# The gated hidden product of a macaron block, kept in the up projection's PSUM bank instead of an SBUF tile

### What does this kernel compute?

```python
x = x + 0.5 * ffn(layernorm(x));  x = x + attn(layernorm(x));  x = x + 0.5 * ffn(layernorm(x))

# ffn, for all hidden columns at once; combine is 0 outside the token's top 2 experts
h = silu(x @ w_gate) * (x @ w_up)
out = (h * combine) @ w_down                 # the shared expert has sigmoid(x @ shared_gate) there

# attn, 16 heads of 8
KVc = cumsum(K[:, :, None] * V[:, None, :]);  Y = Q . KVc;  Y = ((Lm @ Lm.T) Y) @ Wc.T
```

### What does the change do?

The product is written over the up projection in its PSUM bank, and the tile `h32` (four buffers of 128 x 512 in SBUF) is gone. ScalarE reads the bank for `hh`, and VectorE reads it again for `hl`. The bank is in use until `hl` of its block has been taken, so TensorE waits for `hl` of block n-2, and no longer for `h` of block n-2, before up of block n.

```diff
-        sg, cs, sc, h32 = (sb(n, [P, BUFS, TOK]) for n in ("sg", "cs", "sc", "h32"))
+        sg, cs, sc = (sb(n, [P, BUFS, TOK]) for n in ("sg", "cs", "sc"))
...
# ScalarE, rest()
-                    nc.scalar.activation(hh[0:w, b % BUFS], h32[0:w, b % BUFS], ACT.Copy).then_inc(s_hh, 1)
+                    nc.scalar.activation(hh[0:w, b % BUFS], pu[par][0:w, :], ACT.Copy).then_inc(s_hh, 1)
...
# VectorE, start() and main()
-                    nc.vector.tensor_tensor(hl[0:w, b % BUFS], h32[0:w, b % BUFS],
+                    nc.vector.tensor_tensor(hl[0:w, b % BUFS], pu[par][0:w, :],
                                             hh[0:w, b % BUFS].bitcast(F32), ALU.subtract).then_inc(s_hlo, 1)
...
-                    nc.vector.tensor_tensor(h32[0:w, b % BUFS], pu[par][0:w, :], sc[0:w, b % BUFS],
+                    nc.vector.tensor_tensor(pu[par][0:w, :], pu[par][0:w, :], sc[0:w, b % BUFS],
                                             ALU.mult).then_inc(s_h, 1)
...
# TensorE, up()
                 if not isinstance(n, int) or n >= 2:
-                    pe.wait_ge(s_h, n - 1)
+                    pe.wait_ge(s_hlo, n - 1)
```

More of the change, by code:

```diff
@@ L575, in rest @@
                 if before := block_of(i, steady, slot - 1):
-                    _, _, b, n, w, _ = before
+                    _, _, b, n, w, par = before
                     act.wait_ge(s_h, n + 1)
```

### Where does the old version spend its time?

How to read it: one execution, slowest core, us unless ns; L and a number is a source line. 1 busy time by engine, 2 the same in 40 slices (tenths; PEclk the granted TensorE clock), 3 DMA queues, 4 the chain that set the end, 5 groups by cost and what they waited for, 6 DMA issues and landing times. The chain is left out here.

```text
span 701.0 us, 9032 instructions
## 1 busy us (share of the span) xinstructions
PE 589.9 (84%) x2394; PEld 417.0 (59%) x2394; DVE 598.7 (85%) x1224; ACT 347.2 (50%) x633; POOL 373.7 (53%) x299
## 2 busy tenths in 40 slices
PE   2888778987899888988899888988899888976796
PEld 1675336754666556755676556755576656632574
DVE  4677878999899998899889998899889987887874
ACT  3755214743565445754556435753556444620473
POOL 4545243556644765556644666556735655524452
PEclk9999898999999999999999999999999999988997
DMA  6000000000000000000000000000000000000000
GB/s 208 15 1 0 16 1 1 0 17 0 16 0 1 15 16 0 2 15 0 15 0 0 15 15 0 0 15 0 15 0 0 1 15 2 0 1 0 0 16 15
DMA packets 11325, 7.91 MB, mean 11 GB/s; under 512 B 704, under 2 KB 10912, under 8 KB 11296
## 3 DMA queue, kind: packets, MB, share of 16 engines
q1 hardware_dynamic: 10864, 6.80, 3.1%
q10 hardware_dynamic: 432, 0.78, 0.3%
HBM read 5.48 MB, written 2.10 MB: 11 GB/s over the span
## 5 line engine op out<-in xcount | busy, mean ns | idle before, releaser
L478 POOL TENSOR_TENSOR sc<-sg,cs 128x512 f32<-128x512 f32 x128 | 171.0, 1337 | 143.6 <-ACT cs L571 133.1
L787 DVE TENSOR_TENSOR hl<-h,hh 128x512 fp32r<-128x512 f32 (+1 forms) x176 | 156.1, 887 | 30.5 <-ACT hh L580 29.9
L580 ACT ACTIVATE hh<-h 128x512 fp32r<-128x512 f32 (+1 forms) x176 | 111.0, 631 | 128.6 <-DVE h L796 127.6
L568 ACT ACTIVATE sg<-pg 128x512 f32<-128x512 f32 (+1 forms) x176 | 105.0, 597 | 95.6 <-PE pg L866 94.5
L461 POOL TENSOR_TENSOR prod<-cum,qT 128x512 f32<-128x512 f32 x64 | 96.3, 1505 | 100.6 <-DVE cum L778 84.3
L796 DVE TENSOR_TENSOR h<-pu,sc 128x512 f32<-128x512 f32 (+1 forms) x176 | 119.6, 680 | 6.9 <-POOL sc L478 6.7
L778 DVE TENSOR_TENSOR_SCAN cum<-ones,kv 128x512 f32<-128x512 f32 x64 | 119.5, 1867 | 4.7
L988 PE MATMUL py<-hh,wd_h 128*128 128x512 f32 (+1 forms) x176 | 86.8, 493 | 29.6 <-DVE hl L787 29.6
L478 POOL TENSOR_TENSOR sc<-sg,cs_shared 128x512 f32<-128x512 f32 (+1 forms) x48 | 64.2, 1337 | 58.9 <-ACT sg L568 35.0
L968 PE MATMUL pa<-prod,mix 128*128 128x512 f32 x128 | 68.8, 627 | 16.4 <-POOL prod L461 16.3
L571 ACT ACTIVATE cs<-pc 128x512 f32<-128x512 f32 x128 | 75.9, 593 | 0.6 <-PE pc L1013 0.6
(11 more groups left out here) (146 smaller groups left out, 931.0 us busy)
## 6 DMA issues: line engine op xcount, KB each, us to landing
x_next<-in_x SPq DMA_DIRECT2D x8, 256.0 KB, 2.7
out<-x_out SPq DMA_DIRECT2D x8, 256.0 KB, 2.3
cst<-in_const SPq DMA_DIRECT2D x1, 904.0 KB, 8.2
wg_s<-in_wg SPq DMA_DIRECT2D x1, 688.0 KB, 5.0
wu_s<-in_wu ACTq DMA_DIRECT2D x1, 688.0 KB, 8.5
wd_s<-in_wd SPq DMA_DIRECT2D x1, 640.0 KB, 9.7
cst<-in_const ACTq DMA_DIRECT2D x1, 64.0 KB, 2.9
wq_s<-in_wq SPq DMA_DIRECT2D x1, 64.0 KB, 5.1
```

The source lines that it names most:

```text
L478: nc.gpsimd.tensor_tensor(sc[0:w, b % BUFS], sg[0:w, b % BUFS], spread_in(b)[0:w], ALU.mult).then_inc(s_sc, 1)
L568: nc.scalar.activation(sg[0:w, b % BUFS], pg[0:w, :], ACT.Silu).then_inc(s_sg, 1)
L580: nc.scalar.activation(hh[0:w, b % BUFS], h32[0:w, b % BUFS], ACT.Copy).then_inc(s_hh, 1)
L787: nc.vector.tensor_tensor(hl[0:w, b % BUFS], h32[0:w, b % BUFS], hh[0:w, b % BUFS].bitcast(F32), ALU.subtract).then_inc(s_hlo, 1)
```

### How fast was the old version?

| | |
|---|---|
| time, median of 3 runs (lowest to highest) | 706.11 us (703.88 to 707.45) |
| span of the profiled execution | 701.0 us |
| TensorE matmul busy | 589.9 us (84%) |
| VectorE busy | 598.7 us (85%) |
| ScalarE busy | 347.2 us (50%) |
| GpSimd busy | 373.7 us (53%) |
| mean granted TensorE clock | 0.973 of full speed |

### What was predicted before the run?

VectorE (busy about 92% of the middle stretch, slightly ahead) and TensorE were taken to bound the kernel together. A 36 us gain and 32 us of added waiting sum to -4 us: 702 us, 8 times in 10 between 684 and 724.

### What happened to the run time?

Slower: a run takes 4.6% more time than it did.

The changed kernel takes 738.29 us (736.13 to 738.98), the kernel before 706.09 us: ratio 1.0455, 95% interval 1.0424 to 1.0485. It is 32 us slower. The profiled execution spans 737.2 us, against 701.0 before, at a mean granted TensorE clock of 0.967 against 0.973.

What follows compares the result with a forecast made beforehand.

Steps and rivals of the forecast that it cites:

- `hl` at the duration of `h`, which has one input in PSUM, 36 us less on VectorE: On VectorE, hl was to fall from 887 to 680 ns with its input in the bank: 176 x 0.207 = 36 us.
- GpSimd's product 0.2 us shorter in each attention slot: On GpSimd, prod (1.65 us) was to shorten by 0.2 us in each of 56 attention slots: 11 us.
- A gain of 36 us in all: Whole kernel: 25 of VectorE's 36 us counted, as TensorE leads in part, with 11 us from prod: 36 us.
- Attention slots hide the later up: In attention slots the later up was to hide behind GpSimd's prod and sc, which the scan awaits anyway.
- Four places a unit at about 1 us, 32 us: Up late at transposes, keys and values, last mixing matmuls: four places a unit, 8 x 4 x 1 = 32 us added.
- The strongest way to be slower: Later up costs 1 us in eight places a unit: 64 us lost against 36, 734 us; half that excess, 720.

### Why was the prediction wrong?

The main cause of the slowdown is the wait that the change moved, not where the product is kept. Up of block n must now wait until `hl` (the rest half of the hidden product) of block n-2 has been taken from the bank. The side steps that stand behind up in TensorE's program (transposes, keys and values, the mixing matmuls of the attention) wait as well: in slot 15 the transposes began 0.21 us after `hl` had begun, and now begin 1.53 us after it. VectorE then waits for them. With that wait put alone into the kernel before, and the product still in SBUF, it took 765.0 us instead of 706.9: 58 us. The move of the data gives 27 us of it back, and 738.3 us is left. In the changed kernel with up put behind the side steps and the down projection, which waits for the same `hl` anyway, the time was 682.7 us.

The prediction was 702 us, 36 less than measured: the cost of the later up was put at 32 us and measured 58, and the gain was put at 36 us and, behind the later up, measured 27. Point by point:

- **`hl` at the duration of `h`, which has one input in PSUM, 36 us less on VectorE: right.** It went from 887 to 677 ns, 37 us. The Trainium skill, "SBUF — State Buffer", section "Who interferes with whom", says that a VectorE instruction with two SBUF inputs contends with a GpSimd instruction that reads SBUF, and that one with at most one SBUF input, outside the modes that use two ports, does not. The trace agrees: in two kernels with up last that differ in where the product is kept, `hl` took 928 and 676 ns and the attention's product on GpSimd (prod) 1,513 and 1,279 ns; the longest `hl` was 1.75 us with both inputs in SBUF and 0.69 with one in PSUM. No run separated the `hl` read from ScalarE's, which also became shorter (631 to 599 ns for the rounded half).
- **GpSimd's product 0.2 us shorter in each attention slot: right.** Its mean fell from 1,505 to 1,279 ns. What this alone is worth in the kernel's time (I had said 11 us) no run shows.
- **A gain of 36 us in all: right when the wait is free, 9 us too high as it stands in the sum.** It was 38 us with up last (721.0 to 682.7) and 27 us behind the late wait (765.0 to 738.3). An estimated 5 us of the 27 is not the data's move at all, but a lower TensorE clock that came in five units of the one profile and in two of the other. That the gain shrinks because VectorE idles more behind the late wait, so that a shorter step partly lengthens an idle time, is my reading and not tested.
- **Attention slots hide the later up: right, except the first.** In the changed kernel VectorE waited 33 us in total before the product of keys and values (kv), yet the stretch from slot 20 to slot 3 became 0.8 us shorter, and with the late wait alone it was as long as before (25.6 against 25.8 us): the scan behind kv had stood waiting for GpSimd anyway. The first kv of a unit, in slot 18, has nothing to hide behind. With the late wait in the attention slots alone the kernel took 724.4 us, 17 us more, and in the iteration compared all of the loss, 2.6 us, arose there: 1.3 us of waiting and 1.4 of lower clock.
- **Four places a unit at about 1 us, 32 us: this is the step that failed.** The mechanism was the right one, and even its size at the place I looked at (1.2 us forecast at the transposes of the attention's input, 1.27 measured), but I priced a sample of places as if it were all of them, and left out what the new idle time does to TensorE's clock. The wait alone cost 58 us, or 9 us in an iteration: 3 us at the mixing matmuls, about 1.3 at each of the two operand transposes, 1.1 at the values, 0.4 at the logits, 0.3 at the first kv, and 1.8 in small steps between slots 9 and 15. The mixing matmuls alone cost three of my places. Before the change up had run at the start of slot 3, and `hl` came almost 3 us later; after TensorE had stood for it, the six matmuls took 4.43 us, with a granted clock of 0.51 over 2.5 us of them, where they take 2.74 at full clock. That is 1.7 of the 3 us.
- **The strongest way to be slower** (1 us in eight places a unit, 64 us lost against 36 gained, 734 us) came within 5 us of the measured time. That is partly luck: the loss was 58 and not 64, the gain 27 and not 36, and the two errors cancel in part; nor was it 1 us in each place, but 0.3 to 3. Still it was much the better sum, and I let my range end at 724. The trace of before had the evidence: by its weight loads TensorE waited 65 us in total for `hl` before the down projection. Such a wait says that `hl` comes after up and the side steps of the same slot, so that a wait moved in front of up delays all that stands between the two.

### What carries over to other kernels?

When a buffer's release moves to a later reader, list in the producer's program order everything that stands behind the new wait, and look up for each item who wants it next; the wait itself may be free while what is queued behind it is not. Then ask whether the producer can be issued behind another instruction that needs the same event: here that turned 32 us of loss into 24 us of gain. The order is not free by itself: without the product in PSUM it made the kernel 14 us slower. The Trainium skill, "PSUM — Partial Sum Buffer", section "Summary: rules for kernel authors", advises to evacuate promptly, because the memory is small. This case shows another reason: a bank held until a second reader cost 58 us, with no access made slower.

### What did the runs show of the hardware that was not expected?

- A VectorE scan that waits for GpSimd counts as busy. It took 1.22 us with GpSimd idle, and 2.17 us where it began 0.2 us after GpSimd's `sc`, ending 1.1 us after it. Its mean went from 1,867 to 1,444 ns in the changed kernel, 27 us of VectorE's "busy" time that I read as waiting. An engine that seems about 92% busy had more room than that, and part of a new wait in front of such a step costs nothing.
- TensorE's granted clock fell to its lower level after some waits and not after others of the same length. With the late wait in the attention slots alone, up in slot 18 followed 3.17 us without matmuls three times: the clock in the 3.1 us after was 0.51, 0.50 and 1.00. With the late wait everywhere, 2 us of idle time in slot 3 and 1 us of matmuls at full clock were followed by 0.51. The Trainium skill, "TensorE: Matmul & The Clock Gate", section "HAM oscillation — how this bites in real kernels", describes a wait that sends the clock down so that the next burst starts cold. The trace agrees in four of the six units in slot 18, at up to 1.5 us each, and not in the two others.
- `h` written over its own PSUM input took 689 ns against 680 to SBUF: the write in place costs next to nothing.
